# Short VectorE instructions of an attention, gate and expert kernel in another form, and the top-k strike at another place

## The chip, the cores and the metric

The kernel runs on one core of a Trainium2 chip. The metric is the device time of one execution in microseconds (us). The core has TensorE (PE, matrix products into PSUM), VectorE (DVE), ScalarE (ACT), GpSimd (POOL) and a queue that issues DMAs (SP). Each runs its own list of instructions in order and waits on semaphores for the others.

## The reference

Per image of 32 (S = 512 rows, D = 256 features) a modulated layer norm, an attention whose keys and values are rotations of the rows, a second layer norm, and a feed-forward part: one shared expert, and 16 experts that each take the 64 rows of an image with the highest gate score.

```python
h = _layernorm(x) * (1 + ca) + sa
x = x + ga * attention(h)                       # exp((2 + 2*cin) / scale + bias), divided by its norm
h = _layernorm(x) * (1 + cb) + sb
scores = softmax(h @ gate_w.T).transpose(0, 2, 1)
topk_w, topk_idx = jax.lax.top_k(scores, cap)   # cap = 64 of 512 rows, per image and expert
...
eo = (gelu(x_tok @ Wg.T) * (x_tok @ Wu.T)) @ Wd.T * topk_w[..., None]
out = x + gb * (scatter_add(eo) + shared(h))
```

All of it is float32. Each matrix product is done as three, of a rounded high part and the low rest (`mm3`): high*high, high*low, low*high.

## The kernel before

There are two phases. **Phase A** runs over the images as a software pipeline: iteration i does the attention of image i, the second norm, gate and shared expert of image i-1, the end of the shared expert of image i-2 and the first norm of image i+1. The iterations -1 to 10 and 27 to 33 are written out or in short loops; 11 to 26 are a nested loop, eight iterations per turn of the outer one. **Phase B** runs 16 experts by 4 groups of 8 images over the gathered rows. The order of work on each engine is written by hand in `iteration` and `step`, one per engine.

The top-k runs beside phase A. A group of eight images gives 128 rows (8 images by 16 experts) of 512 scores. `group_scores` collects them, TensorE transposes them, `score_rows` copies them out. Then there are eight rounds, one in each iteration from 11 to 18 and 19 to 26, two in each from 27 to 30, and eight in phase B for the last group. A round is `top_best` (the eight highest of a row, L1018) and the strike, `top_strike`: their positions (L1024), their removal (L1025), and two reductions over an axis of length one, which copy the values and the positions into two places each (L1026, L1030). `top_slots` takes the transposed lists of a finished group into `IDX` and `WGT`, and adds there the number of the image's first row from `FIRST`, which GpSimd has filled with 32 memsets at the start.

On VectorE the end of an iteration is: `ln1_modulate` (L915, L918), `gate_max`, `top_best`, then, if a group starts in this iteration (10, 18, 26), the strike and `group_scores`; `hidden(i-1, 1)` (L931), `h1_low` (L807), the strike in all other iterations, in those with two rounds the second `top_best`, `out_norm` (L937), the second strike, `hidden(i-1, 2)`. TensorE does meanwhile `gate_up(i-1, 1)`, the transposes of h1 (L421), half of `a_times_v`, `gate_up(i-1, 2)`, which waits for `hidden(i-1, 1)`, then the keys of the next image and `gate_up(i-1, 3)`, which waits for `hidden(i-1, 2)`. ScalarE casts the high parts (L690 of the hidden values, L676 of h1), then computes the squares (L700) and the gelu (L685). GpSimd does two products over 128x1024 (L1230, L1236), the low part of a hidden chunk (L1221), `FAC` (L1318, waits for `out_norm`) and the next low part.

Earlier in the iteration `score_max` takes the row maxima of two score tiles (L971) and one reduction over three columns, the negated maximum and two constants, that makes the bias of the exp (L976). It is followed by `ln2_centre` (L954) and, after the other two tiles, by `ln2_apply` (L964), on which the h2 transposes on TensorE wait (L473). `out_norm` is a reduction over the pair of `SSQ` and `ZZ`, two columns of one tile.

Of the kernel before, what the change touches and what calls it, by code (L numbers as in the profile page):

```python
# [26 lines left out]
P = 128  # L27
# [21 lines left out]
def block_kernel(nc, x, rot, scale, bias, gate_t, w_exp, w_sh, c, wmod, consts, out):  # L49
# [7 lines left out]
    with ExitStack() as ctx:  # L57
        def sb(name, shape, dt=F32):
            return ctx.enter_context(nc.sbuf_tensor(name, shape, dt))
# [62 lines left out]
        NM = sb("neg_max", [P, T, 3])  # L122
        NB = sb("exp_bias", [P, T])
        Z = sb("exp_sum", [P, T])
        SQ_ZZ = sb("sum_squares", [P, T, 2])
        SSQ, ZZ = SQ_ZZ[:, :, 0], SQ_ZZ[:, :, 1]
# [13 lines left out]
        FIRST = sb("first_token", [P, NG * TT])  # L140
# [49 lines left out]
        cur_ready, first_set = sem("cur_ready"), sem("first_set")  # L190
# [468 lines left out]
        def _(act):  # L659
# [36 lines left out]
            def squares(n, tiles):  # L696
                for t in tiles:
                    act.wait_ge(av_done, n * T + (t // 2 + 1) * 2)
                    wait(act, ssq_done, n * T + t)
                    act.activation(SQ[:, :], PD[:, t * D:(t + 1) * D], ACT.Square,  # L700
                                   accum_out=SQ_ZZ[:, t:t + 1, 0]).then_inc(ssq_done, 1)

# [94 lines left out]
        def _(dve):  # L797
# [46 lines left out]
            def rotations():  # L844
# [12 lines left out]
                dve.tensor_copy(NM[:, :, 1], ncz.to_broadcast((P, T)))  # L857
                link(dve.tensor_copy(NM[:, :, 2], cz.to_broadcast((P, T))))
# [74 lines left out]
            def out_norm(n):  # L933

                dve.wait_ge(zz_ready, n + 1)
                dve.wait_ge(ssq_done, (n + 1) * T)
                dve.tensor_reduce(NSQ[:, :], SQ_ZZ[:, :, :], AX.X, ALU.max).then_inc(norm_sq, 1)  # L937

# [29 lines left out]
            def score_max(n, tiles):  # L968
                for t in tiles:
                    dve.wait_ge(s_done, n * T + t + 1)  # L970
                    dve.tensor_reduce(NM[:, t:t + 1, 0], PC[:, t * S:(t + 1) * S], AX.X, ALU.max,  # L971
                                      negate=True).then_inc(nmax, 1)
                dve.wait_ge(nmax, n * T + t + 1)

                both = slice(tiles[0], tiles[1] + 1)
                dve.tensor_reduce(NB[:, both], NM[:, both, :], AX.X, ALU.add).then_inc(ebias, 2)  # L976

# [24 lines left out]
            def group_scores(g):  # L1002

                wait_apart(dve, sg_ready, (g + 1) * GROUP)
                dve.tensor_reduce(ROW[1][:, :].rearrange("p (t n) -> p t n", t=T),
                                  SG[:, :, bass.ds(g * GROUP, GROUP), :].rearrange("p t b e -> p t (b e)").unsqueeze(3),
                                  AX.X, ALU.max).then_inc(group_set, 1)
# [12 lines left out]
            def top_strike(odd, g, r, before):  # L1020

                src, dst = (ROW[1], ROW[0]) if odd else (ROW[0], ROW[1])
                wait_apart(dve, top_step, before * 3 + 1)
                dve.max_index(BESTU[:, :], BESTV[:, :], src[:, :]).then_inc(top_step, 1)  # L1024
                dve.match_replace(dst[:, :], BESTV[:, :], src[:, :], -1.0).then_inc(top_step, 1)  # L1025
                dve.tensor_reduce(TOPV[:, :, bass.ds(r * 8, 8)],  # L1026
                                  BESTV[:, :].unsqueeze(1).to_broadcast((P, 2, 8)).unsqueeze(3), AX.X, ALU.max)
                wait_apart(dve, top_step, before * 3 + 3)

                dve.tensor_reduce(TOPI[:, :, bass.ds(r * 8, 8)],  # L1030
                                  BESTU[:, :].unsqueeze(1).to_broadcast((P, 2, 8)).unsqueeze(3), AX.X,
                                  ALU.max).then_inc(top_kept, 1)

            def top_slots(g, ps):

                dve.wait_ge(first_set, 1)
                dve.wait_ge(tops_t_ps, g + 1)
                for h in range(2):
                    rows = slice(h * CAP, (h + 1) * CAP)
                    slots = (ps[rows, o:o + P].rearrange("p (q h e) -> p h e q", h=2, e=E)[:, h] for o in (0, P))  # L1040
                    dve.tensor_tensor(IDX[rows, :, bass.ds(g * TT, TT)], next(slots),
                                      FIRST[rows, bass.ds(g * TT, TT)].unsqueeze(1).to_broadcast((CAP, E, TT)), ALU.add)
                    last = dve.tensor_copy(WGT[rows, :, bass.ds(g * TT, TT)], next(slots))
# [8 lines left out]
            def iteration(i, p, half, rounds=(), finish=None, start=None):  # L1052
# [62 lines left out]
                for g, r, before in rounds[:1]:  # L1115
# [3 lines left out]
                    if start is not None:  # L1119
                        top_strike(odd, g, r, before)  # L1120
# [6 lines left out]
                for g, r, before in rounds[:1]:  # L1127
                    if start is None:
                        top_strike(odd, g, r, before)
# [71 lines left out]
        def _(pool):  # L1201
            for q in range(NG * TT):
                for h in range(2):
                    last = pool.memset(FIRST[h * CAP:(h + 1) * CAP, q:q + 1], float((2 * q + h) * S))
            last.then_inc(first_set, 1)
            pool.wait_ge(first_set, 1)
# [32 lines left out]
            def exp_sum_squares(n):  # L1239
                wait_apart(pool, exp_done, (n + 1) * T)  # L1240
                wait_apart(pool, norm_sq, n)
                pool.tensor_tensor(ZZ, Z[:, :], Z[:, :], ALU.mult).then_inc(zz_squared, 1)
                wait_apart(pool, zz_squared, n + 1)
                pool.tensor_scalar(ZZ, ZZ, 1e-8, None, ALU.mult).then_inc(zz_ready, 1)
# [160 lines left out]
```

## Time and profile before

| | |
|---|---|
| time, median of 3 runs | 2358.57 us (2357.7 to 2360.15) |
| profiled execution | 2357.7 us, span 2355.9 us |
| TensorE busy | 2283.5 us (97%), granted clock 0.99 |
| VectorE busy | 1501.3 us (64%) |
| ScalarE busy | 1096.1 us (47%) |
| GpSimd busy | 1491.6 us (63%) |
| chain that ended last | TensorE 90%, VectorE 5%, ScalarE 2%, issue 2%, GpSimd 1% |

The span goes from the first to the last instruction. Busy times of engines overlap. The chain is followed back from the last instruction, at each step to what released it. A matmul's end is modelled, so starts are the safer readings on TensorE. L954 is line 954 of the kernel; L807 is the helper that makes every low part, and is told apart by its tiles. Phase A ends at about 1200 us.

### The profile page before, as it was taken

The numbers are of one execution on the slowest core, as the hardware profiler recorded it, in microseconds if no ns is written. First come the engines' busy times: TensorE is split into PE (matmuls) and PEld (weight loads), VectorE is DVE, ScalarE is ACT, GpSimd is POOL, SyncE is SP. The second block draws the span as 40 slices with busy tenths as digits, with TensorE's granted clock in tenths as the row PEclk, the third lists the DMA queues.
The fourth block names the chain that finished last, engine by engine and source line by source line (L and its number), as shares of the span: only waits on it lengthen the run. The fifth ranks groups of instructions, "written<-read, shape, count | busy, mean of one in ns | idle before, by whom it ended". The sixth has DMA issues, their size and how long they took to land.

```text
span 2355.9 us, 40499 instructions
## 1 busy us (share of the span) xinstructions
PE 2283.5 (97%) x13620; PEld 1991.0 (85%) x13620; DVE 1501.3 (64%) x3100; ACT 1096.1 (47%) x2107; POOL 1491.6 (63%) x1285
## 2 busy tenths in 40 slices
PE   6999999999999999999999999999999999999997
PEld 4788888888878888888778888888888888888886
DVE  6776777777777877888675555545555555555543
ACT  4556656656646656556443333333333333333332
POOL 4566666666666766666545666666666666666664
PEclk9999999999999999999999999999999999999998
DMA  2112212212212122112144443444444444443433
GB/s 96 61 61 72 75 54 72 77 54 71 76 55 72 58 71 72 59 63 77 57 121 83 90 84 61 89 84 88 91 82 61 88 84 87 90 84 61 89 59 45
DMA packets 83001, 175.18 MB, mean 74 GB/s; under 512 B 12272, under 2 KB 47248, under 8 KB 82864
## 3 DMA queue, kind: packets, MB, share of 16 engines
q0 software_dynamic: 49152, 67.14, 17.7%
q1 hardware_dynamic: 33712, 106.05, 13.2%
q8 instruction: 106, 1.74, 0.3%
q14 instruction: 31, 0.25, 0.0%
HBM read 105.84 MB, written 67.31 MB: 73 GB/s over the span
## 4 chain that ended last, share of the span: by engine, by line
PE 90%; DVE 5%; ACT 2%; issue 2%; POOL 1%; DMA 0%; SPq 0%; DVEq 0%; ACTq 0%; POOLq 0%
PE ps L373 28%; PE ps L375 27%; PE ps L374 27%; PE ps L448 2%; PE ps L532 2%; PE ps L473 1%; PE ps L421 1%; DVE hidden_f L931 1%; ACT gelu L685 1%; DVE best_positions L1024 0%; PE ps L490 0%; DVE score_rows L1025 0%; DVE x_t L807 0%; DVE hidden_f L1179 0%; DVE neg_max L971 0%
## 5 line engine op out<-in xcount | busy, mean ns | idle before, releaser
L373 PE MATMUL ps<-x_t,weights 128*128 128x512 f32 x1536 | 612.5, 399 | 11.5 <-issue 5.1
L1331 POOL DMA_INDIRECT out<-x_rows,step_token x256 | 418.3, 1634 | 312.5 <-DVE x_rows L1156 253.7
L374 PE MATMUL ps<-x_t,weights 128*128 128x512 f32 x1536 | 602.0, 392 | 0.0
L375 PE MATMUL ps<-x_t,weights 128*128 128x512 f32 x1536 | 600.8, 391 | 0.0
L373 PE MATMUL ps<-weights,hidden 128*128 128x256 f32 x2048 | 588.3, 287 | 10.3 <-POOL hidden L1221 5.3
L375 PE MATMUL ps<-weights,hidden 128*128 128x256 f32 x2048 | 582.7, 285 | 0.0
L374 PE MATMUL ps<-weights,hidden 128*128 128x256 f32 x2048 | 582.6, 284 | 0.0
L1179 DVE TENSOR_TENSOR hidden_f<-gelu,ps 128x512 f32<-128x512 f32 x256 | 175.7, 686 | 378.9 <-ACT gelu L787 378.9
L373 PEld LDWEIGHTS ps<-weights,hidden 128*128 128x128 f32 x2048 | 394.8, 193 | 19.5 <-issue 8.6
L787 ACT ACTIVATE gelu<-ps 128x512 f32<-128x512 f32 x256 | 152.5, 596 | 539.1 <-PE ps L375 539.1
L374 PEld LDWEIGHTS ps<-weights,hidden 128*128 128x128 f32 x2048 | 395.0, 193 | 6.1
L375 PEld LDWEIGHTS ps<-weights,hidden 128*128 128x128 f32 x2048 | 395.2, 193 | 0.0
L373 PEld LDWEIGHTS ps<-x_t,weights 128*128 128x128 f32 x1536 | 290.2, 189 | 81.8 <-issue 15.3
L375 PEld LDWEIGHTS ps<-x_t,weights 128*128 128x128 f32 x1536 | 289.2, 188 | 63.2
L374 PEld LDWEIGHTS ps<-x_t,weights 128*128 128x128 f32 x1536 | 290.3, 189 | 50.5
L1272 POOL DMA_INDIRECT x_rows<-h_rows,step_token x256 | 255.2, 997 | 113.2 <-issue 59.6
L1186 DVE TENSOR_TENSOR hidden<-hidden_f,hidden 128x512 fp32r<-128x512 f32 x256 | 176.7, 690 | 128.8 <-ACT hidden L791 128.3
L791 ACT CAST hidden<-hidden_f 128x512 fp32r<-128x512 f32 x256 | 160.1, 625 | 186.9 <-DVE hidden_f L1179 186.8
L807 DVE TENSOR_TENSOR x_t<-ps,x_t 128x512 fp32r<-128x512 f32 x256 | 164.4, 684 | 41.1 <-ACT x_t L676 36.5
L685 ACT ACTIVATE gelu<-ps 128x512 f32<-128x512 f32 x128 | 76.5, 598 | 235.1 <-PE ps L375 235.1
L1230 POOL TENSOR_TENSOR stage<-stage,rot_rows 128x1024 f32<-128x1024 f32 x32 | 76.5, 2391 | 168.9 <-DVE stage L918 155.8
L931 DVE TENSOR_TENSOR hidden_f<-gelu,ps 128x512 f32<-128x512 f32 x128 | 88.0, 688 | 137.9 <-ACT gelu L685 133.8
(178 smaller groups left out, 3633.2 us busy)
## 6 DMA issues: line engine op xcount, KB each, us to landing
pairs<-mod_rows SPq DMA_DIRECT2D x36, 512.0 KB, 4.4
x_rows<-in_x SPq DMA_DIRECT2D x32, 512.0 KB, 3.5
h_rows<-stage SPq DMA_DIRECT2D x32, 512.0 KB, 2.6
out<-y_rows SPq DMA_DIRECT2D x32, 512.0 KB, 2.9
stage<-in_wg SPq DMA_DIRECT2D x16, 512.0 KB, 3.7
stage<-in_wd SPq DMA_DIRECT2D x16, 512.0 KB, 6.4
stage<-in_wu SPq DMA_DIRECT2D x16, 512.0 KB, 5.1
mod_rows<-mod_rows SPq DMA_DIRECT2D x31, 256.0 KB, 3.2
```

The costliest lines, as they stand in the source:

```text
L373: pe.matmul(o, lhs(HI), rhs(HI), start=start, stop=False)
L374: pe.matmul(o, lhs(HI), rhs(LO), start=False, stop=False)
L375: return pe.matmul(o, lhs(LO), rhs(HI), start=False, stop=stop)
L685: act.activation(GEL[:, fc % 2, :], gu_bank(n, fc)[:, 0:S], ACT.Gelu).then_inc(gelu_done, 1)
L787: act.activation(GEL[:, fc % 2, :], bank[:, 0:S], ACT.Gelu).then_inc(egelu_done, 1)
L791: act.copy(H[g % 2][:, HI, fc, :], HM[:, fc % 2, :]).then_inc(ehid_hi, 1)
L807: return dve.tensor_tensor(o, full, hi.bitcast(F32), ALU.subtract)
L931: dve.tensor_tensor(HM[:, fc % 2, :], GEL[:, fc % 2, :], gu_bank(n, fc)[:, S:], ALU.mult).then_inc(mul_done, 1)
L1179: dve.tensor_tensor(HM[:, fc % 2, :], GEL[:, fc % 2, :], bank[:, S:], ALU.mult).then_inc(emul_done, 1)
L1186: dve.tensor_tensor(H[g % 2][:, LO, fc, :], HM[:, fc % 2, :], H[g % 2][:, HI, fc, :].bitcast(F32), ALU.subtract).then_inc(ehid_lo, 1)
L1272: pool.indirect_dma_start(out=X[:, g % 2, t * D:(t + 1) * D], out_offset=None, in_=h2_dram, in_offset=bass.IndirectOffsetOnAxis(ap=ICUR[j] ...
L1331: pool.indirect_dma_start(out=out_rows, out_offset=bass.IndirectOffsetOnAxis(ap=ICUR[g][:, t:t + 1], axis=0), in_=X1[:, g % 2, t * D:(t + ...
```

## The change

The bias of the exp is a tensor_scalar that adds two columns of `SCB` to the negated maximum, instead of a reduction over three columns. `out_norm` is a tensor_tensor of two tiles instead of a reduction over pairs. `group_scores` is a copy instead of a reduction over an axis of length one. In the strike the positions are copied by a tensor_scalar that adds the first row's number from a constant column (`C_BASE`); so `FIRST`, its memsets and its semaphore are gone, and `top_slots` only copies. The first strike of an iteration stands right behind `top_best` in every iteration, ahead of `hidden(i-1, 1)` and `h1_low`. The second one of an iteration keeps its place.

```diff
--- before.py
+++ after.py
@@ -119,11 +119,11 @@
         RS = [sb(f"rstd{j}", [P, T]) for j in range(2)]
         NMR = sb("neg_mean_rstd", [P, T])
         WARM = sb("gelu_warm", [P, 1])
-        NM = sb("neg_max", [P, T, 3])
+        NM = sb("neg_max", [P, T])
         NB = sb("exp_bias", [P, T])
         Z = sb("exp_sum", [P, T])
-        SQ_ZZ = sb("sum_squares", [P, T, 2])
-        SSQ, ZZ = SQ_ZZ[:, :, 0], SQ_ZZ[:, :, 1]
+        ZZ = sb("exp_sum_sq", [P, T])
+        SSQ = sb("sum_squares", [P, T])
         NSQ = sb("norm_squares", [P, T])
         FAC = sb("out_factor", [P, T])
         GMX = sb("gate_max", [P, T])
@@ -137,7 +137,6 @@
         BESTU = sb("best_positions", [P, 8], U32)
         TOPI = sb("top_indices", [P, 2, CAP])
         IDX = sb("slot_token", [P, E, NG * TT], U32)
-        FIRST = sb("first_token", [P, NG * TT])
         WGT = sb("slot_weight", [P, E, NG * TT])
         ICUR = [sb(f"step_token{j}", [P, TT], U32) for j in range(4)]
         WCUR = [sb(f"step_weight{j}", [P, TT]) for j in range(4)]
@@ -187,7 +186,7 @@
 
         pairs_in, group_set, sgt_ps, row_ready, top_step, top_kept, tops_t_ps, tops_read = map(
             sem, ("pairs_in", "group_set", "sgt_ps", "row_ready", "top_step", "top_kept", "tops_t_ps", "tops_read"))
-        cur_ready, first_set = sem("cur_ready"), sem("first_set")
+        cur_ready = sem("cur_ready")
         gathered = [sem(f"gathered{j}") for j in range(2)]
         tx_done, tx_hi, tx_lo = map(sem, ("tx_done", "tx_hi", "tx_lo"))
         egu_done, egelu_done, emul_done, ehid_hi, ehid_lo, edown_done, eo_ready = map(
@@ -698,7 +697,7 @@
                     act.wait_ge(av_done, n * T + (t // 2 + 1) * 2)
                     wait(act, ssq_done, n * T + t)
                     act.activation(SQ[:, :], PD[:, t * D:(t + 1) * D], ACT.Square,
-                                   accum_out=SQ_ZZ[:, t:t + 1, 0]).then_inc(ssq_done, 1)
+                                   accum_out=SSQ[:, t:t + 1]).then_inc(ssq_done, 1)
 
             def rows_hi(s, p):
                 for k in range(KD):
@@ -854,8 +853,6 @@
                 link(dve.tensor_scalar(r2, SCB[:, 2:3], 2.0, None, ALU.mult))
                 link(dve.tensor_tensor(cz, r2, SCB[:, 1:2], ALU.add))
                 link(dve.tensor_scalar(ncz, cz, -1.0, None, ALU.mult))
-                dve.tensor_copy(NM[:, :, 1], ncz.to_broadcast((P, T)))
-                link(dve.tensor_copy(NM[:, :, 2], cz.to_broadcast((P, T))))
                 link(dve.tensor_tensor(CS[:, 0, :], COS[:, 0, :], COS[:, 1, :], ALU.mult))
                 link(dve.tensor_tensor(CS[:, 1, :], SIN[:, 0, :], SIN[:, 1, :], ALU.mult))
                 link(dve.tensor_tensor(CS[:, 2, :], COS[:, 0, :], SIN[:, 1, :], ALU.mult))
@@ -934,7 +931,7 @@
 
                 dve.wait_ge(zz_ready, n + 1)
                 dve.wait_ge(ssq_done, (n + 1) * T)
-                dve.tensor_reduce(NSQ[:, :], SQ_ZZ[:, :, :], AX.X, ALU.max).then_inc(norm_sq, 1)
+                dve.tensor_tensor(NSQ[:, :], ZZ[:, :], SSQ[:, :], ALU.max).then_inc(norm_sq, 1)
 
             def attention_out(n, p, loads):
                 dve.wait_ge(mod_in[p], loads * 16)
@@ -968,12 +965,13 @@
             def score_max(n, tiles):
                 for t in tiles:
                     dve.wait_ge(s_done, n * T + t + 1)
-                    dve.tensor_reduce(NM[:, t:t + 1, 0], PC[:, t * S:(t + 1) * S], AX.X, ALU.max,
+                    dve.tensor_reduce(NM[:, t:t + 1], PC[:, t * S:(t + 1) * S], AX.X, ALU.max,
                                       negate=True).then_inc(nmax, 1)
                 dve.wait_ge(nmax, n * T + t + 1)
 
                 both = slice(tiles[0], tiles[1] + 1)
-                dve.tensor_reduce(NB[:, both], NM[:, both, :], AX.X, ALU.add).then_inc(ebias, 2)
+                dve.tensor_scalar(NB[:, both], NM[:, both], SCB[:, 5:6], SCB[:, 4:5], ALU.add,
+                                  ALU.add).then_inc(ebias, 2)
 
             def weights_lo(n, tiles):
 
@@ -1002,9 +1000,9 @@
             def group_scores(g):
 
                 wait_apart(dve, sg_ready, (g + 1) * GROUP)
-                dve.tensor_reduce(ROW[1][:, :].rearrange("p (t n) -> p t n", t=T),
-                                  SG[:, :, bass.ds(g * GROUP, GROUP), :].rearrange("p t b e -> p t (b e)").unsqueeze(3),
-                                  AX.X, ALU.max).then_inc(group_set, 1)
+                dve.tensor_copy(ROW[1][:, :].rearrange("p (t n) -> p t n", t=T),
+                                SG[:, :, bass.ds(g * GROUP, GROUP), :].rearrange("p t b e -> p t (b e)")
+                                ).then_inc(group_set, 1)
 
             def score_rows(g, ps):
 
@@ -1027,20 +1025,18 @@
                                   BESTV[:, :].unsqueeze(1).to_broadcast((P, 2, 8)).unsqueeze(3), AX.X, ALU.max)
                 wait_apart(dve, top_step, before * 3 + 3)
 
-                dve.tensor_reduce(TOPI[:, :, bass.ds(r * 8, 8)],
-                                  BESTU[:, :].unsqueeze(1).to_broadcast((P, 2, 8)).unsqueeze(3), AX.X,
-                                  ALU.max).then_inc(top_kept, 1)
+                dve.tensor_scalar(TOPI[:, :, bass.ds(r * 8, 8)], BESTU[:, :].unsqueeze(1).to_broadcast((P, 2, 8)),
+                                  CONST[:, bass.ds(g + C_BASE, 1)], None, ALU.add).then_inc(top_kept, 1)
 
             def top_slots(g, ps):
 
-                dve.wait_ge(first_set, 1)
                 dve.wait_ge(tops_t_ps, g + 1)
                 for h in range(2):
                     rows = slice(h * CAP, (h + 1) * CAP)
-                    slots = (ps[rows, o:o + P].rearrange("p (q h e) -> p h e q", h=2, e=E)[:, h] for o in (0, P))
-                    dve.tensor_tensor(IDX[rows, :, bass.ds(g * TT, TT)], next(slots),
-                                      FIRST[rows, bass.ds(g * TT, TT)].unsqueeze(1).to_broadcast((CAP, E, TT)), ALU.add)
-                    last = dve.tensor_copy(WGT[rows, :, bass.ds(g * TT, TT)], next(slots))
+                    for o, dst in ((0, IDX), (P, WGT)):
+                        last = dve.tensor_copy(
+                            dst[rows, :, bass.ds(g * TT, TT)],
+                            ps[rows, o:o + P].rearrange("p (q h e) -> p h e q", h=2, e=E)[:, h])
                 last.then_inc(tops_read, 1)
 
             def rows_lo(s, p):
@@ -1116,17 +1112,13 @@
                     odd = 0 if len(rounds) == 2 else 1 - p
                     wait_apart(dve, top_kept, before)
                     top_best(odd)
-                    if start is not None:
-                        top_strike(odd, g, r, before)
+                    top_strike(odd, g, r, before)
                 if start is not None:
                     group_scores(start)
                 if valid(i - 1):
                     hidden(i - 1, 1)
                 if valid(i + 1):
                     h1_low(i + 1)
-                for g, r, before in rounds[:1]:
-                    if start is None:
-                        top_strike(odd, g, r, before)
                 if len(rounds) > 1:
                     wait_apart(dve, top_kept, rounds[1][2])
                     top_best(1)
@@ -1199,11 +1191,6 @@
 
         @block.gpsimd
         def _(pool):
-            for q in range(NG * TT):
-                for h in range(2):
-                    last = pool.memset(FIRST[h * CAP:(h + 1) * CAP, q:q + 1], float((2 * q + h) * S))
-            last.then_inc(first_set, 1)
-            pool.wait_ge(first_set, 1)
             pool.wait_ge(consts_in, 16)
             pool.wait_ge(rot_sq, 1)
             pool.tensor_tensor(RN[:, :, :].rearrange("p a k -> p (a k)"), RN[:, :, :].rearrange("p a k -> p (a k)"),
@@ -1239,9 +1226,9 @@
             def exp_sum_squares(n):
                 wait_apart(pool, exp_done, (n + 1) * T)
                 wait_apart(pool, norm_sq, n)
-                pool.tensor_tensor(ZZ, Z[:, :], Z[:, :], ALU.mult).then_inc(zz_squared, 1)
+                pool.tensor_tensor(ZZ[:, :], Z[:, :], Z[:, :], ALU.mult).then_inc(zz_squared, 1)
                 wait_apart(pool, zz_squared, n + 1)
-                pool.tensor_scalar(ZZ, ZZ, 1e-8, None, ALU.mult).then_inc(zz_ready, 1)
+                pool.tensor_scalar(ZZ[:, :], ZZ[:, :], 1e-8, None, ALU.mult).then_inc(zz_ready, 1)
 
             def v_low(n):
```

## Rows read from the trace of the kernel before

**Rows 1.** Stretches: start:end, length, busy time (count) of each engine, clock, DMA.
```profile
402.00:1144.00 742.00, 729.81 (x4495) 633.40 (x4494) 587.38 (x1386) 437.58 (x911) 496.46 (x392) 1.00 0.20 66
```

**Rows 2.** Groups by form on VectorE: count | busy us, mean ns | idle before.
```profile
L976 DVE TENSOR_REDUCE exp_bias<-neg_max 128x2 f32<-128x6 f32 x64 | 10.2, 159 | 7.1
...
L868 DVE TENSOR_SCALAR rot_f<-consts,k_cos_sin 128x128 f32<-128x128 f32 x2 | 0.6, 286 | 0.1
...
L869 DVE SCALAR_TENSOR_TENSOR rot_f<-consts,k_cos_sin,rot_f 128x128 f32<-128x128 f32 x2 | 0.7, 350 | 0.1
...
L866 DVE TENSOR_SCALAR k_cos_sin<-k_cos_sin,scale_bias,consts 128x2 f32<-128x2 f32 x1 | 0.3, 289 | 0.0
```

**Rows 3.** Single lines L954 and L1215: durations in ns, min/median/max.
```profile
L954 DVE SCALAR_TENSOR_TENSOR tmp_rows<-x_rows,mean_var,pairs x128: 470/474/1605, 64.8 to 1169.5; 128x256 f32<-128x256 f32 x128
...
L1215 POOL TENSOR_SCALAR rstd<-mean_var x64: 225/229/438, 8.6 to 1168.5; 128x4 f32<-128x4 f32 x64
```

**Rows 4.** Order of time around `ln2_centre`, iterations 11 and 12: start us, us, what.
```profile
423.61 1.68 DVE L964 SCALAR_TENSOR_TENSOR stage<-tmp_rows,rstd,pairs 128x256 f32<-128x256 f32 x4
425.42 1.09 PE L473 MATMUL ps<-consts,stage 128*128 128x128 f32 x8
...
453.07 2.42 POOL L1258 TENSOR_TENSOR v_rows<-v_rows,stage 128x1024 f32<-128x1024 f32 x1
...
454.16 2.79 DVE L954 SCALAR_TENSOR_TENSOR tmp_rows<-x_rows,mean_var,pairs 128x256 f32<-128x256 f32 x4
455.43 0.43 POOL L1215 TENSOR_SCALAR rstd<-mean_var 128x4 f32<-128x4 f32 x1
458.49 1.68 DVE L964 SCALAR_TENSOR_TENSOR stage<-tmp_rows,rstd,pairs 128x256 f32<-128x256 f32 x4
...
460.68 1.04 PE L473 MATMUL ps<-consts,stage 128*128 128x128 f32 x8
```

**Rows 5.** Order of time around the strike of iteration 11.
```profile
438.43 2.39 POOL L1230 TENSOR_TENSOR stage<-stage,rot_rows 128x1024 f32<-128x1024 f32 x1 [4.97 <-DVE stage L918]
438.61 0.69 DVE L1018 MAX8 best_values<-score_rows 128x8 f32<-128x512 f32 x1
...
439.23 0.69 DVE L931 TENSOR_TENSOR hidden_f<-gelu,ps 128x512 f32<-128x512 f32 x1
...
440.78 2.41 POOL L1236 TENSOR_TENSOR v_rows<-stage,rot_rows 128x1024 f32<-128x1024 f32 x1
...
442.31 0.40 PE L373 MATMUL ps<-x_t,weights 128*128 128x512 f32 x1
```

**Rows 6.** Order of time, iteration 12, the same place.
```profile
475.65 2.41 POOL L1236 TENSOR_TENSOR v_rows<-stage,rot_rows 128x1024 f32<-128x1024 f32 x1
...
477.36 0.40 PE L373 MATMUL ps<-x_t,weights 128*128 128x512 f32 x1
```

**Rows 7.** Order of time around the strike of iteration 18.
```profile
683.95 0.70 DVE L1018 MAX8 best_values<-score_rows 128x8 f32<-128x512 f32 x1
...
685.14 0.69 DVE L1024 FIND_INDEX8 best_positions<-best_values,score_rows 128x8 uint32<-128x512 f32 x1 [0.30 <-issue]
...
686.09 2.39 POOL L1236 TENSOR_TENSOR v_rows<-stage,rot_rows 128x1024 f32<-128x1024 f32 x1
...
686.59 0.17 DVE L1030 TENSOR_REDUCE top_indices<-best_positions 128x16 f32<-128x16 uint32 x1
...
687.53 0.68 DVE L931 TENSOR_TENSOR hidden_f<-gelu,ps 128x512 f32<-128x512 f32 x1
...
688.45 1.29 POOL L1221 TENSOR_TENSOR hidden<-hidden_f,hidden 128x512 fp32r<-128x512 f32 x1
```

**Rows 8.** Order of time, iteration 27, its second strike.
```profile
1018.52 1.27 POOL L1221 TENSOR_TENSOR hidden<-hidden_f,hidden 128x512 fp32r<-128x512 f32 x1
...
1019.03 0.17 DVE L1030 TENSOR_REDUCE top_indices<-best_positions 128x16 f32<-128x16 uint32 x1
...
1020.00 0.47 PE L373 MATMUL ps<-x_t,weights 128*128 128x512 f32 x1 [0.95 <-DVE hidden_f L931]
```

## The prediction

> **What bounds the kernel now.** I read the stretches of the profile first: between 402 and 1144 us, the steady part of the attention and gate phase, TensorE is busy 729.8 of 742 us [rows 1]. So TensorE's own work sets the time there, and everything on VectorE is free as long as no matmul group waits for it. The change edits VectorE's instructions in exactly this stretch, and it takes no matmul away. A gain can therefore come only out of the 12.2 us in which TensorE idles; a loss has no such limit. The question is how much room VectorE's results have before TensorE asks for them, and what could eat it. For that I read the groups of instructions by form (what one costs), two single lines (how far one line's durations spread), and the order of time of four iterations.
>
> The spread is the key reading. `ln2_centre` (L954) reads two tensors from SBUF. Its median is 474 ns but its longest is 1605 ns [rows 3]. The order of time shows why: the first L954 starts at 454.16, inside GpSimd's 2.4-us `v_sum` (L1258, 453.07 to 455.49), and its group of four takes 2.79 us where the free group L964 takes 1.68 [rows 4]. So a VectorE instruction with two SBUF inputs stands still until GpSimd's tensor operation has ended. It gets its turn there: the GpSimd instruction queued right behind `v_sum` (L1215) then takes 0.43 us against its median of 229 ns [rows 3, 4]. An instruction with one input does not stand still: `top_indices` (L1030) starts at 686.59, 0.5 us into a GpSimd operation of 2.39 us, and takes its 0.17 us [rows 7].
>
> **The change, part by part.** Four one-input reductions become instructions of another kind: `exp_bias` (64 times) and `top_indices` (32) become tensor_scalar, `norm_squares` (32) a tensor_tensor with two SBUF inputs, `group_scores` (4) a copy. What does a tensor_scalar do when it meets a GpSimd operation? No row shows one that does. Bound below: nothing, as the reduction of [rows 7]. Bound above: it waits for the rest of the operation, as L954. The Trainium skill says the same of the cause ("SBUF — State Buffer", section "SBUF: two separate sides": the port pair shared with GpSimd is an exclusive lock for a VectorE operation in a 2-port mode or with two SBUF inputs). By that rule, the trace agrees for two inputs (1605 ns against 474), and the sum would be the upper bound; no row here shows it for a 2-port mode.
>
> *The strike is moved (18 iterations).* After `top_best` VectorE now does hidden(1), at 439.23 in iteration 11 [rows 5], and `h1_low`, and only then the strike (max_index, match_replace, two reductions). In the new order the strike stands ahead of hidden(1), so behind its last instruction queue hidden(1), `h1_low`, on ScalarE the casts of hidden(1) and of h1 and gelu(2), and on TensorE gate_up(2), which waits for hidden(1). Where the last instruction falls is shown by iteration 18, which has this order already: `top_best` starts at 683.95, `top_indices` at 686.59, of which 0.3 is an idle ahead of max_index, so 2.34 to 2.64 us after [rows 7]. GpSimd's second rotation product (L1236) starts 2.17 us after `top_best` and lasts 2.41 [rows 5]. So the tensor_scalar comes some 0.2 us after L1236 has begun and waits to its end, 443.19. From the end of `top_indices` over a hidden step to TensorE's next matmul takes 0.80 us (1019.20 to 1020.00, [rows 8]). So gate_up(2) starts at 443.99 instead of 442.31: 1.68 us [rows 5]. In the next iteration L1236 ends at 478.06, gate_up(2) starts at 478.86 instead of 477.36: 1.50 us [rows 6]. Fourteen single-round iterations alternate between these two: 7 x 1.68 + 7 x 1.50 = 22.3 us. Later waits are not lengthened: `h1_low` and the gelu shift with gate_up(2), and its matmuls cover them as now.
>
> *Iterations 18 and 26* strike first already. Now `top_indices` waits until L1236 ends (688.48), and `group_scores`, now a copy right behind it, meets the GpSimd operation that follows (L1221, 688.45 to 689.74) and waits again. With a copy of about 0.35 us (an estimate from the 286 ns of 128 columns), hidden(1) starts at about 690.1 instead of 687.53 [rows 7]: 2.6 us, which reaches the end of the iteration, since `score_rows` moves with it. 2 x 2.6 = 5.2 us. Bound below, if the copy slips in ahead: 1.3 each.
>
> *Iterations 27 to 30* have two rounds. The first costs as above, 1.5. The second strike has stood at the end all along; its `top_indices` starts at 1019.03 inside L1221 (1018.52 to 1019.79), so it would wait 0.76 more, and TensorE already idles 0.95 us for the step behind it [rows 8]. With small shifts 2.5 each, between 1.5 and 2.8: 4 x 2.5 = 10 us.
>
> *exp_bias.* Two pointer scalars cost 289 ns against 159 [rows 2], 0.13 us twice an iteration. The first meets `v_sum` and waits until 455.49. But L954 behind it waits for that anyway: it now starts there, and with 1.68 us for four ends at 457.2 instead of 456.95, 0.25 later. Together `ln2_apply` (L964) ends 0.4 later. TensorE's h2 transposes ask 0.51 us after it has ended in one iteration (460.17 to 460.68), 0.13 in another (425.29 to 425.42) [rows 4]. With most iterations at 0.4 to 0.5, I charge 0.08 on average: 32 x 0.08 = 2.6 us. Bounds: 0 (hidden) and 32 x 0.3 = 10. The exp itself starts later by 1.4 us at first and 0.6 at the end, covered by the matmuls of down() until 460.68.
>
> *The rest.* `norm_squares` may wait for GpSimd's hidden_lo(0), but the operation that waits for it stands behind hidden_lo(0) on GpSimd anyway: 0.1 us, covered by gate_up(2). Iteration 10's group copy meets the first rotation product; hidden(1) has over 2 us of room there: 0.3. Eight strikes of the expert phase meet gathers or nothing: 0.5 in all. The slot copies, the two constant columns and the memsets of `first_token` lie off TensorE's path: nothing gained but tenths; if their cover were gone, under 1 us.
>
> Sum: 22.3 + 5.2 + 10 + 2.6 + 0.3 + 0.5 = 41 us. The profiled execution took 2357.7 us (span 2355.9 and 1.8 around it), so 2398.7; the median of the three runs is 0.9 higher. I predict 2399 us. What a measurement of this kernel can tell from no change is about 0.2%, 4.7 us.
>
> **Rivals.**
> *A. The short instructions do not wait* (not slower). A tensor_scalar of 2 or 16 elements passes like the reduction. Then the moved strike delays hidden(1) until `top_best` + 2.93 us (2.64, and 0.29 for the dearer instruction [rows 2, 7]), 441.54, and gate_up(2) could start at 442.21: before the 442.31 of today [rows 5]. All 18 are hidden; exp_bias leaves 0.26 us against that room, about 1 us in all: 2359. For it: no row of a tensor_scalar that meets GpSimd, and very few elements. Against it: L954 waits before it has moved anything. It decides if the strike ends within 3.0 us of the start of `top_best`. The Trainium skill speaks against it too ("Vector Engine (DVE) Microarchitecture Reference", section "5.1 Performance modes": even two elements per partition, with one source in SBUF, run in the 2-port mode); no row here shows whether they do.
> *B. The strike comes in ahead of L1236.* If `top_indices` is issued 0.2 us earlier, it waits only for the first product's end at 440.82, and the fourteen are hidden. What is left, iterations 18 and 26 to 30 and exp_bias, is about 12 us: 2370. Against it: 2.34 us after `top_best` is later than 2.17.
> *C. The wait is for two GpSimd operations.* If L1221 goes first at 443.19, each of the 20 iterations loses 1.29 us more: 2424. Against it is the turn that L954 got ahead of L1215.
>
> **How the numbers follow.** Forecast 0.65 (its own range 2385 to 2412), A 0.14, B 0.08, C 0.06; 0.07 remains for mixtures. Leaving out A and the edges leaves 2364 to 2424 at 8 in 10. Faster by over 0.2% would need 4.7 of the 12.2 idle us from edits off the path: 0.02. Within 0.2% is A and a bit of the mixtures: 0.14. Slower: 0.84.
>
> **What would show it.** In the profile after, `top_indices` as a tensor_scalar has a mean far above 0.23 us, near 2 us where L1236 runs; gate_up(2) in strike iterations has a wait for hidden_f (L931) of about 1.6 us, where there is none now; TensorE idles some 40 us more than now; `exp_bias` falls into two durations, 0.29 and about 1.5 us; L954's longest falls from 1605 towards 474 ns. Iterations without a strike keep their time but for tenths. It is wrong if `top_indices` keeps a narrow spread (A), or if its waits end with L1230 (B) or with L1221 (C).

## The result: 2397.74 us, 1.7% slower

The changed kernel takes 2397.74 us (median of 4 runs, 2396.78 to 2400.62) against 2359.36 us of the kernel before in the same comparison. The ratio is 1.0167, 95% interval 1.0154 to 1.0179. The profiled execution has a span of 2396.5 us against 2355.9.

**Where TensorE's time went.** First the two lines of the profile after that say which engine sets the end: the busy times, and the chain that ended last by engine.

```profile
PE 2288.7 (96%) x13620; PEld 1989.4 (83%) x13620; DVE 1558.3 (65%) x3098; ACT 1091.5 (46%) x2107; POOL 1483.4 (62%) x1253
...
PE 69%; DVE 16%; issue 7%; ACT 4%; POOL 3%; DMA 0%; DVEq 0%; SPq 0%; ACTq 0%; POOLq 0%
```

The count of matmuls is the same, and their busy time grew by 5 us only. VectorE has 57 us more busy time with two instructions fewer, and its share of the chain rose from 5 to 16%. The stretch from 402 us to the end of the attention iterations, which was [rows 1], is now (start:end, length, busy time and count of each engine, clock, DMA):

```profile
402.00:1185.00 783.00, 738.40 (x4505) 635.47 (x4504) 638.29 (x1388) 434.72 (x914) 491.70 (x394) 0.99 0.19 63
```

TensorE idles 44.6 us there in place of 12.2, with the same granted clock within 0.01. The stretch is 41 us longer: 32.4 of them are idle time, and 8.6 are counted as busy, which the strike of iteration 11 below explains in part.

**The four new forms.** The groups of VectorE in the profile after (line, operation, shapes, count | busy us, mean ns | idle before):

```profile
L973 DVE TENSOR_SCALAR exp_bias<-neg_max,scale_bias 128x2 f32<-128x2 f32 x64 | 54.2, 848 | 7.0
...
L1028 DVE TENSOR_SCALAR top_indices<-best_positions,consts 128x16 uint32 x12 | 25.6, 2136 | 1.8 <-issue 1.0
...
L1028 DVE TENSOR_SCALAR top_indices<-best_positions,consts 128x16 f32<-128x16 uint32 x20 | 23.1, 1156 | 0.9 <-issue 0.3
...
L934 DVE TENSOR_TENSOR norm_squares<-exp_sum_sq,sum_squares 128x4 f32<-128x4 f32 x32 | 10.7, 333 | 17.7 <-ACT squares L699 15.5
...
L1003 DVE COPY score_rows<-scores 128x512 f32<-128x512 f32 x2 | 2.9, 1456 | 0.0
...
L1003 DVE COPY score_rows<-scores 128x512 f32 x2 | 0.8, 412 | 0.0
```

`exp_bias` was 159 ns [rows 2] and `top_indices` 170: their means are now 5 to nearly 13 times that, for the same few elements. `norm_squares`, now with two SBUF inputs, was 161 ns and has a mean of 333: 24 of the 32 keep to 142 to 277 ns, and 8, those of iterations 2 to 9, which start inside a GpSimd operation, take 658 to 883. The copy shows both faces of the new form: 412 ns where it runs freely, against 0.69 us as a reduction, and a mean of 1456 for the two of which one, in iteration 10, waited (2494 ns).

**The strike of iteration 11**, which answers to [rows 5]. In order of time (start us, us, engine, line):

```profile
439.77 2.38 POOL L1217 TENSOR_TENSOR stage<-stage,rot_rows 128x1024 f32<-128x1024 f32 x1 [4.97 <-DVE stage L915]
...
439.95 0.68 DVE L1016 MAX8 best_values<-score_rows 128x8 f32<-128x512 f32 x1
...
442.12 2.38 POOL L1223 TENSOR_TENSOR v_rows<-stage,rot_rows 128x1024 f32<-128x1024 f32 x1
442.40 2.13 DVE L1028 TENSOR_SCALAR top_indices<-best_positions,consts 128x16 uint32 x1 [0.17 <-issue]
...
443.53 0.28 PE L374 MATMUL ps<-weights,hidden 128*128 128x256 f32 x1
...
444.45 0.68 DVE L928 TENSOR_TENSOR hidden_f<-gelu,ps 128x512 f32<-128x512 f32 x1
...
445.18 0.50 PE L372 MATMUL ps<-x_t,weights 128*128 128x512 f32 x1 [1.37 <-DVE hidden_f L928]
```

`top_indices` starts 0.28 us after GpSimd's second product and ends at 444.53, when that product has ended (444.50). Only then can hidden(1) run, and TensorE, which waits for it, has stood still for 1.37 us. All fourteen single rounds show such a line, with 1.33 to 1.46 us.

An iteration gets longer by more than this idle time. The last matmul ahead of the wait starts at 443.53, so from its start to the next start it is 1.65 us. Before, it was 0.11:

```profile
442.20 0.28 PE L375 MATMUL ps<-weights,hidden 128*128 128x256 f32 x1
...
442.31 0.40 PE L373 MATMUL ps<-x_t,weights 128*128 128x512 f32 x1
```

The difference is 1.54 us; the 0.17 above the idle time lies in the modelled end of the matmul at 443.53 and is counted as busy.

**The bias of the exp** in iteration 12, which answers to [rows 4]:

```profile
456.09 2.40 POOL L1245 TENSOR_TENSOR v_rows<-v_rows,stage 128x1024 f32<-128x1024 f32 x1
457.14 1.38 DVE L973 TENSOR_SCALAR exp_bias<-neg_max,scale_bias 128x2 f32<-128x2 f32 x1
458.43 1.68 DVE L951 SCALAR_TENSOR_TENSOR tmp_rows<-x_rows,mean_var,pairs 128x256 f32<-128x256 f32 x4
```

The wait has moved from `ln2_centre` (2.79 us for its four, now 1.68) to the instruction ahead of it. Both ends of `v_sum` and of `exp_bias` fall on 458.5.

**Where in the run the time was lost.** The starts of the h2 transposes (L473 before, L472 after) mark the iterations. The table gives how much longer the distance between two such starts is than before, in us, summed over kinds of iteration. An interval carries the strike of the iteration in which it begins. The rows below the first belong to the experiments.

| kernel | up to iteration 10 | from 10 | 14 single rounds | from 18 and 26 | from 27 to 30 | last | sum |
|---|---|---|---|---|---|---|---|
| changed | 1.1 | 0.4 | 24.1 | 3.5 + 1.3 | 9.8 | 0.9 | 41.1 |
| e1 order only | -0.9 | 0.0 | 0.2 | -0.3 + 0.0 | -1.1 | 0.6 | -1.4 |
| e2 forms only | 1.5 | 0.3 | 0.8 | 0.9 + 2.9 | 3.5 | 0.0 | 10.0 |
| e3 order and index | -0.5 | 0.0 | 22.4 | 1.2 + 1.4 | 9.1 | 1.1 | 34.7 |
| e4 bias only | 3.6 | -0.1 | 0.9 | -0.9 - 0.1 | 0.0 | -0.1 | 3.2 |
| e5 half product | 1.9 | 0.2 | 8.9 | 2.4 + 0.3 | 5.5 | 0.8 | 20.0 |
| e6 immediate | 0.1 | 0.0 | 22.2 | 2.2 + 3.1 | 9.1 | 0.8 | 37.5 |
| e7 index behind hidden | 3.0 | 0.4 | 1.0 | 1.6 + 2.9 | 2.6 | 0.6 | 12.1 |
| e8 bias singly | -0.6 | -0.1 | -0.4 | -0.6 - 0.3 | 0.0 | 0.0 | -2.0 |
| e9 singly and order | -0.2 | -0.1 | -0.4 | -0.8 - 0.3 | -1.2 | -0.5 | -3.5 |
| e10 = e8 again | 0.1 | -0.1 | -0.4 | -0.1 - 0.3 | 0.0 | 0.6 | -0.2 |

Each row is one profile. The last two columns of e8 and e10, which are the same kernel, show how far two profiles differ: the sums by 1.8 us, while the fourteen single rounds and iterations 27 to 30 agree within 0.1. The column "from 10" holds the iteration in which the first group is copied.

### The profile page after: what moved, and what is told of

It is laid out like the page before. It is cut to its first block, busy times and chain, and to the rows that moved or that the text cites. A ratio compares the mean times of both kernels' runs of the same rounds, so it can differ in the third digit from the quotient of the medians.

```text
span 2396.5 us, 40463 instructions
## 1 busy us (share of the span) xinstructions
PE 2288.7 (96%) x13620; PEld 1989.4 (83%) x13620; DVE 1558.3 (65%) x3098; ACT 1091.5 (46%) x2107; POOL 1483.4 (62%) x1253
## 4 chain that ended last, share of the span: by engine, by line
PE 69%; DVE 16%; issue 7%; ACT 4%; POOL 3%; DMA 0%; DVEq 0%; SPq 0%; ACTq 0%; POOLq 0%
PE ps L372 22%; PE ps L373 21%; PE ps L374 21%; PE ps L531 2%; DVE hidden_f L928 2%; DVE bn_stats L811 2%; ACT stage L668 1%; DVE neg_max L968 1%; DVE stage L912 1%; DVE stage L915 1%; DVE x_t L806 1%; ACT gelu L684 1%; DVE score_rows L1023 1%; PE ps L447 1%; POOL rstd L1204 1%
## 5 line engine op out<-in xcount | busy, mean ns | idle before, releaser
L1171 DVE TENSOR_TENSOR hidden_f<-gelu,ps 128x512 f32<-128x512 f32 x256 | 175.6, 686 | 379.3 <-ACT gelu L786 325.4
L1208 POOL TENSOR_TENSOR hidden<-hidden_f,hidden 128x512 fp32r<-128x512 f32 x128 | 165.1, 1299 | 14.7 <-ACT hidden L689 14.6
```

Source lines behind the costliest of these rows:

```text
L1171: dve.tensor_tensor(HM[:, fc % 2, :], GEL[:, fc % 2, :], bank[:, S:], ALU.mult).then_inc(emul_done, 1)
L1208: pool.tensor_tensor(HID[:, LO, fc, :], HM[:, fc % 2, :], HID[:, HI, fc, :].bitcast(F32), ALU.subtract).then_inc(hid_lo, 1)
```

## The experiments

One theory stood against three rivals. The theory: the new forms wait for GpSimd's operation, and the moved place only decides who waits with them. The rivals: the place itself costs; the form has a fixed price whatever GpSimd does; the pointer operand is what waits.

### e1: the order alone

```diff
                     top_best(odd)
-                    if start is not None:
-                        top_strike(odd, g, r, before)
+                    top_strike(odd, g, r, before)
...
-                for g, r, before in rounds[:1]:
-                    if start is None:
-                        top_strike(odd, g, r, before)
```

> The kernel before with the strike moved ahead of hidden(1) and nothing else: all four operations stay reductions, and the slot numbers are added from FIRST as before. Theory (the new forms wait for GpSimd's operation, the place alone is covered): the strike ends 2.6 us after the start of top_best, hidden(1) is done before gate_up(2) asks; time within 3 us of before, 2356 to 2362. Rival (the place costs by itself: 1.7 us of VectorE work ahead of hidden(1)): 18 moved strikes at about 1.7 us, 2385 to 2395.

Measured: 2359.62 us, ratio 1.0002 (0.9993 to 1.0011). The same place in iteration 11 of this kernel, with `top_indices` still a reduction:

```profile
439.93 2.41 POOL L1232 TENSOR_TENSOR v_rows<-stage,rot_rows 128x1024 f32<-128x1024 f32 x1
440.15 0.17 DVE L1030 TENSOR_REDUCE top_indices<-best_positions 128x16 uint32 x1
440.35 0.69 DVE L931 TENSOR_TENSOR hidden_f<-gelu,ps 128x512 f32<-128x512 f32 x1
```

It starts 0.22 us into GpSimd's product, as in the changed kernel, and takes 0.17 us. So the place costs nothing: the 18 moved strikes change the time by -0.9 us together, 0.2 in the single rounds and -1.1 in iterations 27 to 30.

### e2: the forms alone

The change without the edit of e1: the strike stays behind `h1_low`.

> All four new forms, the strike at its old place behind h1_low. Theory: top_indices now meets GpSimd's hidden-low operation and waits some 0.5 us, which the gelu covers, in the single-round iterations; iterations 18 and 26 lose 1.3 to 3 each, 27 to 30 about 1 each, exp_bias 0.5 to 2.6 in all: 2363 to 2372. Rival (the place alone costs): no change, 2356 to 2361.

Measured: 2370.29 us, ratio 1.0052 (1.0038 to 1.0066). The source line of `top_indices` (durations in ns, min/median/max):

```profile
L1028 DVE TENSOR_SCALAR top_indices<-best_positions,consts x32: 234/478/2228, 445.7 to 1247.4; 128x16 f32<-128x16 uint32 x20, 128x16 uint32 x12
```

At the old place it meets the short rest of another GpSimd operation, a median of 478 ns, and that is covered: the fourteen single rounds cost 0.8 us together. The forms alone cost 11 us, the order alone nothing, both together 38: the loss is neither part's but that of the wait ahead of hidden(1).

### e3: order and top_indices

The edit of e1, and of the forms only `top_indices` (with `FIRST` gone); `exp_bias`, `norm_squares` and `group_scores` stay reductions.

> The strike moved and top_indices a tensor_scalar (with FIRST gone, since the base is added there); exp_bias, norm_squares and group_scores stay reductions. Theory: this pair carries nearly all of the change, 24 in the fourteen single rounds, about 3 in iterations 18 and 26, 10 in 27 to 30: 2393 to 2398. Rival (exp_bias or the others carry a good part): under 2385.

Measured: 2390.89 us, ratio 1.0133 (1.0117 to 1.0148). That is 2 us under the stated range and 32 over before: the pair carries 32 of the 38 us. The profiled execution was the slowest of the four, 2396.34 us; its iterations give 34.7.

### e4: exp_bias alone

```diff
-                dve.tensor_reduce(NB[:, both], NM[:, both, :], AX.X, ALU.add).then_inc(ebias, 2)
+                dve.tensor_scalar(NB[:, both], NM[:, both], SCB[:, 5:6], SCB[:, 4:5], ALU.add,
+                                  ALU.add).then_inc(ebias, 2)
```

> Only exp_bias is a tensor_scalar, all else as before. Theory: its first instance of an iteration waits to the end of v_sum, mean about 0.85 us against 0.16, and nearly all is covered: 0.5 to 3 us over before, 2359 to 2362. Rival (the late exp reaches TensorE): over 2365.

Measured: 2362.64 us, ratio 1.0016 (1.0007 to 1.0025), just over the range. A row of its first image:

```profile
39.36 1.78 DVE L974 TENSOR_SCALAR exp_bias<-neg_max,scale_bias 128x2 f32<-128x2 f32 x1
```

In the fourteen single rounds the edit costs 0.9 us together, 0.07 each, and in the later iterations nothing that one profile shows: it is as good as covered. The first 75 us show more: there the second `exp_bias` meets a GpSimd operation too and takes 1.78 us. That nothing covers it, as the pipeline is not yet full, is likely but not shown. The five kernels with the two-element `exp_bias` lie at 1.1 to 3.6 us up to iteration 10, the six others at -0.9 to 0.1; how much of it is this wait and how much the scatter of the first loads isn't settled.

### e5: half of GpSimd's product

```diff
+                tt = T if at(n, 0) else T // 2
-                pool.tensor_tensor(V_ROWS[:, :, :], H1R, ROT_ROWS[:, 0, :].unsqueeze(1).to_broadcast((P, T, D)),
-                                   ALU.mult).then_inc(h1r_read, 1)
+                pool.tensor_tensor(V_ROWS[:, 0:tt, :], H1R[:, 0:tt, :],
+                                   ROT_ROWS[:, 0, :].unsqueeze(1).to_broadcast((P, tt, D)),
+                                   ALU.mult).then_inc(h1r_read, 1)
```

> The changed kernel with GpSimd's second rotation product cut to half of its rows (from image 1 on two of four row tiles are left out, so v is not rotated fully there). VectorE's instructions are untouched. Theory (top_indices waits for the end of that product): the product takes 1.2 us less, so every wait behind it shortens by 1.2 and the fourteen single rounds lose 0.3 to 0.6 us each in place of 1.7; with iterations 18, 26 and 27 to 30 shortened too, some 20 to 27 us less than the changed kernel: 2370 to 2378. Rival (a fixed price of the new form, whatever GpSimd does): 2396 to 2399 as before.

The kernel leaves out half of the rotation of v from image 1 on, so it does not compute what the reference does; it is there for its time alone. Measured: 2378.6 us, ratio 1.0084 (1.0067 to 1.01), 0.6 over the range and 19 us under the changed kernel. Iteration 11:

```profile
442.82 1.29 POOL L1224 TENSOR_TENSOR v_rows<-stage,rot_rows 128x512 f32<-128x512 f32 x1
...
443.10 1.05 DVE L1028 TENSOR_SCALAR top_indices<-best_positions,consts 128x16 uint32 x1 [0.17 <-issue]
...
444.79 0.50 PE L372 MATMUL ps<-x_t,weights 128*128 128x512 f32 x1 [0.28 <-DVE hidden_f L928]
```

GpSimd's product is 1.09 us shorter, `top_indices` 1.08, TensorE's wait 1.09 (1.37 to 0.28). No instruction of VectorE was touched. This is the wait, dosed.

### e6: an immediate in place of the pointer

```diff
-                dve.tensor_reduce(TOPI[:, :, bass.ds(r * 8, 8)],
-                                  BESTU[:, :].unsqueeze(1).to_broadcast((P, 2, 8)).unsqueeze(3), AX.X,
-                                  ALU.max).then_inc(top_kept, 1)
+                dve.tensor_scalar(TOPI[:, :, bass.ds(r * 8, 8)], BESTU[:, :].unsqueeze(1).to_broadcast((P, 2, 8)),
+                                  0.0, None, ALU.add).then_inc(top_kept, 1)
```

with the order of e1.

> The kernel before with the strike moved, and top_indices a tensor_scalar that adds the constant 0.0, with no pointer operand; the base still comes from FIRST. Theory (the form that takes two elements at a time waits, pointer or not): waits as with the pointer, mean of the single rounds about 2.1 us, time 2388 to 2396. Rival (it is the pointer operand, read from SBUF, that waits): mean below 0.2 us, time 2356 to 2362.

Measured: 2394.93 us, ratio 1.0153 (1.0136 to 1.017).

```profile
L1030 DVE TENSOR_SCALAR top_indices<-best_positions x32: 174/2156/2294, 441.2 to 1274.9; 128x16 f32<-128x16 uint32 x20, 128x16 uint32 x12
```

Without a pointer the shortest is 174 ns in place of 233, and the median is 2156 ns against 2130 in the changed kernel. The pointer costs its 60 ns, and the wait is there without it.

### e7: hidden(1) ahead of top_indices

```diff
                 if valid(i - 1):
                     hidden(i - 1, 1)
+                for g, r, before in rounds[:1]:
+                    if start is None:
+                        top_index(g, r, before)
```

where `top_index` is the last instruction of the strike of the changed kernel, taken out of it.

> The changed kernel with one instruction moved: in the iterations that did not start a group, the first round's top_indices stands behind hidden(1) instead of ahead of it. It still waits for GpSimd's product. Theory (the wait costs because hidden(1) is queued behind it): the fourteen single rounds cost nothing, the rest stays (18, 26: 1.3 to 3; 27 to 30: 1 each, their second round; exp_bias about 1.5): 2364 to 2372, with top_indices still about 1.4 us long. Rival (the wait costs wherever it stands): over 2385.

Measured: 2370.23 us, ratio 1.0045 (1.0028 to 1.0062), 27 us under the changed kernel. Iteration 11:

```profile
444.03 2.41 POOL L1232 TENSOR_TENSOR v_rows<-stage,rot_rows 128x1024 f32<-128x1024 f32 x1
444.05 0.68 DVE L928 TENSOR_TENSOR hidden_f<-gelu,ps 128x512 f32<-128x512 f32 x1
444.65 1.83 DVE L1030 TENSOR_SCALAR top_indices<-best_positions,consts 128x16 uint32 x1
446.39 1.28 DVE L806 TENSOR_TENSOR x_t<-ps,x_t 128x512 fp32r<-128x512 f32 x2
```

`top_indices` still waits, 1.83 us. But what is queued behind it is now `h1_low`, which TensorE asks for later, and the fourteen single rounds cost 1.0 us in place of 24.1.

### e8: one element at a time

```diff
-                dve.tensor_scalar(NB[:, both], NM[:, both], SCB[:, 5:6], SCB[:, 4:5], ALU.add,
-                                  ALU.add).then_inc(ebias, 2)
+                for t in tiles:
+                    dve.tensor_scalar(NB[:, t:t + 1], NM[:, t:t + 1], SCB[:, 5:6], SCB[:, 4:5], ALU.add,
+                                      ALU.add).then_inc(ebias, 1)
```

on top of e4.

> The kernel before with exp_bias as tensor_scalar instructions of one element per partition, four an iteration in place of two of two elements. Theory in its narrow form (only an instruction that can take two elements at a time waits): with one element there is no second, so none of them waits, all at 0.23 to 0.3 us, though the first pair runs inside v_sum. Wide form (any tensor_scalar between SBUF tensors waits): the first of an iteration takes about 1.4 us as in the pairwise form. Time 2358 to 2363 in both.

Measured: 2357.13 us, ratio 0.9991 (0.9981 to 1.0). First the line of e4, whose instructions take two elements each, for comparison:

```profile
L974 DVE TENSOR_SCALAR exp_bias<-neg_max,scale_bias x64: 287/804/1972, 36.0 to 1142.8; 128x2 f32<-128x2 f32 x64
```

and then e8, the line and one iteration:

```profile
L975 DVE TENSOR_SCALAR exp_bias<-neg_max,scale_bias x128: 264/270/276, 35.6 to 1137.3; 128x1 f32<-128x1 f32 x128
...
452.11 2.39 POOL L1258 TENSOR_TENSOR v_rows<-v_rows,stage 128x1024 f32<-128x1024 f32 x1
...
453.03 0.45 DVE L975 TENSOR_SCALAR exp_bias<-neg_max,scale_bias 128x1 f32<-128x1 f32 x2
```

None of 128 waits; the longest is 276 ns, though the first pair runs inside `v_sum` in every iteration, 64 instructions in all. The same operation, operands and pointers, with one element per partition in place of two: no wait. So the narrow form of the theory holds, for `exp_bias`; `top_indices` was not tried with one element.

### e9 and e10: both parts in the form that doesn't wait

e9 is e8 with the edit of e1; e10 is e8 once more.

> The kernel before with exp_bias as one-element tensor_scalar instructions and the strike moved, top_indices left a reduction: both parts of the change in the form that does not wait. Theory: no instruction of VectorE waits for GpSimd but ln2_centre, as before; iterations 27 to 30 gain some 0.3 us each from the earlier strike, as in the run with the order alone: 2355 to 2360. Rival (the parts add costs that single runs hid): over 2363.

> The kernel of e8_bias_singly once more with more rounds: was its 0.9991 a gain? If it is one, the ratio stays at 0.998 to 0.9995 with an interval below 1; if not, the interval holds 1.

Measured: e9 2355.92 us, ratio 0.9988 (0.9979 to 0.9997); e10 2358.09 us, ratio 0.9996 (0.9987 to 1.0005). So e8 alone isn't shown to be a gain. e9 is 42 us faster than the changed kernel, and against before it stands at -0.12%, with an interval that stays just under 1. Its profile gives 1.2 us in iterations 27 to 30, as e1 does.

## Why the prediction was right, point by point

The time came out, 2399 against 2397.74, and so did the mechanism that carries most of it. The match of the sums, 41 against 41.1 us over the iterations, is closer than the steps behind it and in part luck: terms that were too small and too large cancel, and 2.0 us (1.1 up to iteration 10, 0.9 in the last interval) belong to no term of the prediction. In the medians of the comparison the change costs 38.4. The terms:

- *The upper bound for a tensor_scalar.* Right, and shown by e5, e6 and e8 together: it waits for the rest of GpSimd's operation (e5), needs no pointer for that (e6), and doesn't if it has but one element to take (e8). The Trainium skill ("SBUF — State Buffer", section "SBUF: two separate sides") has a VectorE operation in a 2-port mode and a GpSimd operation exclude each other for the whole of the one that starts first; the trace agrees (2.13 us for `top_indices` beside the product, 0.23 alone). The Trainium skill ("Vector Engine (DVE) Microarchitecture Reference", section "5.1 Performance modes") gives that mode to a copy or tensor_scalar between SBUF tensors whose outermost dimension above one is even, or odd and of the same size in both; the trace agrees for two elements against one (804 ns median against 270), and no run here has an odd number above one.
- *The rivals.* The strike of iteration 11 ends at 444.53, 4.58 us after the start of `top_best` and not within 3.0, so A is out. It ends with GpSimd's second product (444.50), not with the first (B) and not with the operation behind it (C).
- *Fourteen single rounds*: 24.1 us against 22.3. With `top_indices` and the order alone it is 22.4 (e3), and `exp_bias` alone gives 0.9 (e4); the other 0.8 isn't traced. The steps inside the 22.3 were less exact than the sum. From the end of `top_indices` to the next matmul it takes 0.65 us, where I charged 0.80 (and, in rival A, 0.67), so gate_up(2) starts 1.53 us later after `top_best` in iteration 11 and not 1.68, and 1.44 in iteration 12 and not 1.50. The iterations nevertheless grow by 1.60 to 1.82 us each, without the two values in turn that I forecast.
- *Iterations 18 and 26*: 4.8 us against 5.2, but not by the step that I gave. I had the copy of `group_scores` wait for the GpSimd operation that follows. It did not:

```profile
699.80 2.38 POOL L1223 TENSOR_TENSOR v_rows<-stage,rot_rows 128x1024 f32<-128x1024 f32 x1
...
699.98 2.23 DVE L1028 TENSOR_SCALAR top_indices<-best_positions,consts 128x16 f32<-128x16 uint32 x1
...
702.13 0.41 DVE L1003 COPY score_rows<-scores 128x512 f32 x1
702.14 1.54 POOL L1208 TENSOR_TENSOR hidden<-hidden_f,hidden 128x512 fp32r<-128x512 f32 x1
702.27 0.33 PE L545 MATMUL ps<-consts,top_indices 128*128 128x128 f32 x1 [0.78 <-DVE top_indices L1028]
```

  This is iteration 18. `top_indices` and the product end together, the copy takes its 0.41 us at once, and it is GpSimd's L1208 that waits: 1.54 us in place of 1.29 [rows 7]. The step was mis-sized: 1.3 us by iteration 26, my lower bound. And the path was not the one that I followed: TensorE waits 0.78 us for `top_indices` itself (0.79 in iteration 26, none before), at the transposes of the finished group's lists (L545), which I had left out; hidden(1) starts 1.2 us later after `top_best`. In the interval after iteration 18 another 2 us come in, of which 1.7 lie in a longer idle of TensorE at issue where the outer loop jumps back (7.39 against 5.71 us). Over the five kernels of the table with the full wait of `top_indices` there (changed, e2, e3, e6, e7), the interval from 18 gives 0.9 to 3.5 us and the one from 26 gives 1.3 to 3.1; what sets them I haven't found. So 4.8 against 5.2 is luck.
- *Iterations 27 to 30*: 9.8 us against 10. The second round's wait, in the changed kernel's iteration 27:

```profile
1050.77 1.27 POOL L1208 TENSOR_TENSOR hidden<-hidden_f,hidden 128x512 fp32r<-128x512 f32 x1
...
1051.28 0.79 DVE L1028 TENSOR_SCALAR top_indices<-best_positions,consts 128x16 f32<-128x16 uint32 x1
```

  It starts 0.51 us into GpSimd's operation, as before [rows 8], and ends with it: 0.79 us long, 0.62 more than the 0.17 of the reduction. I had counted the whole rest of 0.76 as extra. TensorE's idle time behind it grows by 0.77 all the same, from 0.95 to 1.72; the other 0.15 isn't traced.
- *exp_bias*: it falls into two durations as said (0.29 us, and 1.38 where I gave about 1.5), and `ln2_centre` gave up its wait, as said. In the single rounds it costs 0.07 us each (e4), against the 0.08 that I charged. What I left out is the start, where the kernels with this form lose 1.1 to 3.6 us; how much of it is the wait stays open (e4).
- *`norm_squares`* waits in iterations 2 to 9 and is covered there: the intervals from 2 to 9 grow by 0.16 us at most.
- *The place itself* free (e1), *iteration 10* 0.4 against 0.3, and nothing gained from the memsets and copies: as said. The 0.5 us for the strikes of the expert phase no profile shows: behind the last h2 transposes the changed kernel takes 0.5 us less than before, and between the kernels of the table that part scatters by over 4 us.

What made this predictable was a row that had nothing to do with the change: the spread of L954, 474 to 1605 ns [rows 3].

## What to carry to other kernels

Look at a line's longest duration beside its median: a group of VectorE that reads two SBUF tensors and stretches shows the wait on GpSimd that a tensor_scalar or copy of two or more elements between SBUF tensors would meet too. Such a short instruction is priced by what GpSimd runs at that moment, and by what is queued behind it, not by its own 0.2 us; a reduction over an axis of length one, or one element per partition, does the same work without the wait. Edits can cost more together than the sum of each alone (here 0 and 11 us, and 38 together): judge an order together with the forms of what it puts in front.

## What the runs showed that I had not expected

- The switch between waiting and not waiting lies between one and two elements per partition: 270 ns median and 276 longest of 128 instructions with one (e8), 804 and 1972 of 64 with two (e4).
- VectorE gets its turn twice in a row at the end of a GpSimd operation, though GpSimd's next is ready: in iteration 18 two instructions pass (0.41 us for the second), and the GpSimd operation behind them is 0.25 us longer. Iteration 26 shows the same, with 1.55 us.
- Two tensor inputs of four elements are enough for the wait: `norm_squares` takes 161 ns as a reduction and up to 883 as a tensor_tensor that meets a GpSimd operation.
